# Attention sums over two pairs instead of four, index columns staged by ScalarE, pads on many rows

## The edit

Padding and sums go by 2 pairs (`SG2`) instead of 4: the bound on pairs becomes 996, which makes 42 chunks. Each accumulator takes two pairs, and each group of four has two additions to `acc`, with a tile number each; `half_done` counts halves where `mm_done` counted groups. TensorE loads two tile numbers for each group of four in `pick_er`. The index columns are copied by ScalarE two chunks ahead. Pads of the edge list get types 0, 5, 10, ... in place of 0, so that their table rows differ; unused token slots name token 29 p, where p is the partition, in place of 0.

```diff
@@ -22,7 +22,8 @@
 NB = -(-E // P)
 G = 4
 CH = 24
-MOSTPAIRS = (NB + NT - 1 + NT * (G - 1)) // G * G
+SG2 = 2
+MOSTPAIRS = (NB + NT - 1 + NT * (SG2 - 1)) // SG2 * SG2
 NCH = -(-MOSTPAIRS // CH)
 NPAIR = NCH * CH
 NGR = CH // G
@@ -201,7 +202,7 @@
         def _(g):
             g.memset(raw[:, 0, :, :], PAD_SRC).then_inc(filled, 1)
             g.memset(raw[:, 1, :, :], PAD_DST).then_inc(filled, 1)
-            g.memset(raw[:, 2, :, :], 0).then_inc(filled, 1)
+            g.iota(raw[:, 2, :, :], [[0, NRG], [5, P]], base=0, channel_multiplier=0).then_inc(filled, 1)
             g.memset(C.x[:, NT - 1, :], 0.0).then_inc(filled, 1)
             g.iota(C.iota[:, :], [[1, P]], base=0, channel_multiplier=0,
                    allow_small_or_imprecise_dtypes=True).then_inc(consts, 1)
@@ -250,9 +251,9 @@
             c.link(v.tensor_copy(endb[:, :], pcount[:, NT + 2:2 * NT + 2]))
             c.link(v.tensor_tensor(count[:, :], endb[:, :], firstb[:, 0:NT], ALU.subtract))
 
-            c.link(v.tensor_scalar(count[:, :], count[:, :], float(G - 1), None, ALU.add))
+            c.link(v.tensor_scalar(count[:, :], count[:, :], float(SG2 - 1), None, ALU.add))
             c.link(v.tensor_copy(icount[:, :], count[:, :]))
-            c.link(v.tensor_scalar(icount[:, :], icount[:, :], -G, None, ALU.bitwise_and))
+            c.link(v.tensor_scalar(icount[:, :], icount[:, :], -SG2, None, ALU.bitwise_and))
             c.link(v.tensor_copy(count[:, :], icount[:, :]))
             c.link(v.tensor_tensor_scan(offend[:, :], ones_t[:, :], count[:, :], 0.0, ALU.mult, ALU.add))
 
@@ -648,8 +649,9 @@
         exin_ready = sem("exin_ready")
         ex_ready = sem("ex_ready")
         scaled = sem("scaled")
-        mm_done = sem("mm_done")
         acc_done = sem("acc_done")
+        half_done = sem("half_done")
+        NH = G // SG2
         sc_ready = sem("sc_ready")
         ch0 = sem("dve_attn0")
         ch1 = sem("dve_attn1")
@@ -659,18 +661,22 @@
         ctx.callback(clear, nc, sems)
         block = ctx.enter_context(nc.Block())
 
+        def part(tab, k, n0, n):
+
+            if isinstance(k, int):
+                return tab[:, k * CH + n0:k * CH + n0 + n]
+            return tab[:, bass.ds(k * CH + n0, n)]
+
         @block.gpsimd
         def _(g):
             with g.Fori(0, NCH // 2) as i:
                 for u in range(2):
                     k = 2 * i + u
-                    g.wait_ge(mm_done, NGR * k + 2)
-                    g.tensor_copy(gidx[u][:, :], C.fidx[:, bass.ds(k * CH, CH)]).then_inc(idx_ready, 1)
                     g.wait_ge(idx_ready, k + 1)
                     for b in range(CH):
                         if b % (2 * G) == 0:
 
-                            g.wait_ge(mm_done, NGR * k + b // G + 2)
+                            g.wait_ge(half_done, NH * (NGR * k + b // G + 2))
                             g.nop(nofuse=True)
                         g.indirect_dma_start(gat[u][:, b, 0:FW], None, D.tab.rearrange("n (r f) -> (n r) f", f=FW),
                                              bass.IndirectOffsetOnAxis(ap=gidx[u][:, b:b + 1], axis=0)
@@ -708,6 +714,10 @@
                         last = a.activation(row, row, ACT.Copy, scale=ex[:, h, j:j + 1])
                 last.then_inc(scaled_act, 1)
 
+            def indices(k, u):
+
+                a.activation(gidx[u][:, :], part(C.fidx, k, 0, CH), ACT.Copy).then_inc(idx_ready, 1)
+
             def start(k):
 
                 act.wait_ge(sd_turned, k + 1)
@@ -718,7 +728,7 @@
                              prow[0:1, 0:4 * ROWS].rearrange("o (a b) -> o a b", b=CH), ACT.Copy
                              ).then_inc(rows_copied, 1)
 
-            def chunk(k, u, more):
+            def chunk(k, u, more, more2):
                 if more:
                     act.wait_ge(er_ready, k + 1)
                     copy(k + 1, 1 - u, 0)
@@ -730,6 +740,8 @@
                     copy(k + 1, 1 - u, 3)
                 act.wait_ge(exin_ready, k + 1)
                 a.activation(ex[:, :, :], exin[:, :, :], ACT.Exp).then_inc(ex_ready, 1)
+                if more2:
+                    indices(k + 2, u)
                 a.activation(gat[u][:, :, F:FW].rearrange("p b h -> p h b"), exin[:, :, :], ACT.Exp)
                 act.wait_ge(ex_ready, k + 1)
                 for n in range(NGR):
@@ -739,6 +751,8 @@
                 if more:
                     start(k + 1)
 
+            indices(0, 0)
+            indices(1, 1)
             act.sem_inc(hot_long, NGR)
             act.wait_ge(er_ready, 1)
             for n in range(NGR):
@@ -746,9 +760,9 @@
             start(0)
             with act.Fori(0, NCH // 2 - 1) as i:
                 for u in range(2):
-                    chunk(2 * i + u, u, True)
-            chunk(NCH - 2, 0, True)
-            chunk(NCH - 1, 1, False)
+                    chunk(2 * i + u, u, True, True)
+            chunk(NCH - 2, 0, True, False)
+            chunk(NCH - 1, 1, False, False)
 
         @block.vector
         def _(dve):
@@ -770,12 +784,6 @@
             dve.sem_inc(ers_ready, 1)
             dve.sem_inc(acc_done, 2)
             N1, N2, N3 = 3, 11, 4
-
-            def part(tab, k, n0, n):
-
-                if isinstance(k, int):
-                    return tab[:, k * CH + n0:k * CH + n0 + n]
-                return tab[:, bass.ds(k * CH + n0, n)]
 
             def one_hot(k, n):
 
@@ -838,12 +846,13 @@
 
                 def add(n):
 
-                    t = dve.value_load(part(C.tpi, k, G * n, 1), min_val=0, max_val=NT)
-                    dve.wait_ge(mm_done, NGR * (k + 2) + n + 1)
-                    if n:
-                        dve.wait_ge(acc_done, NGR * k + n + 2)
-                    tile = C.acc[:, bass.ds(t, 1), :].rearrange("p o f -> p (o f)")
-                    v.tensor_tensor(tile, tile, pacc[:, n % 2, 0:GW], ALU.add).then_inc(acc_done, 1)
+                    for j in range(NH):
+                        t = dve.value_load(part(C.tpi, k, G * n + SG2 * j, 1), min_val=0, max_val=NT)
+                        dve.wait_ge(half_done, NH * (NGR * (k + 2) + n) + j + 1)
+                        if n or j:
+                            dve.wait_ge(acc_done, NH * (NGR * k + n) + j + 2)
+                        tile = C.acc[:, bass.ds(t, 1), :].rearrange("p o f -> p (o f)")
+                        v.tensor_tensor(tile, tile, pacc[:, j, 0:GW], ALU.add).then_inc(acc_done, 1)
 
                 dve.wait_ge(rows_copied, k + 1)
                 lf, ff, df, dl = (rows[:, j, :, :] for j in range(4))
@@ -895,7 +904,7 @@
 
                 t0 = dve.value_load(part(C.tpi, k, 0, 1), min_val=0, max_val=NT)
                 dve.wait_ge(sc_ready, k + 1)
-                dve.wait_ge(acc_done, NGR * k + 2)
+                dve.wait_ge(acc_done, NH * NGR * k + 2)
                 tile = C.acc[:, bass.ds(t0, 1), :].rearrange("p o f -> p (o f)")
                 fv = prow[:, 400:400 + H]
                 c.link(v.tensor_tensor(tile[:, 0:F].rearrange("p (h d) -> p h d", h=H),
@@ -939,7 +948,7 @@
         def _(pe):
             t_ = nc.tensor
             pe.sem_inc(er_ready, 1)
-            pe.sem_inc(mm_done, 2 * NGR)
+            pe.sem_inc(half_done, 2 * NH * NGR)
 
             def turn(k, n):
 
@@ -953,10 +962,12 @@
             def pick_er(k, n):
 
                 at = k * CH + G * n
-                t = pe.value_load(C.tpi[0:1, at:at + 1] if isinstance(k, int) else C.tpi[0:1, bass.ds(at, 1)],
-                                  min_val=0, max_val=NT)
+                ts = [pe.value_load(C.tpi[0:1, at + j:at + j + 1] if isinstance(k, int)
+                                    else C.tpi[0:1, bass.ds(at + j, 1)], min_val=0, max_val=NT)
+                      for j in range(0, G, SG2)]
                 pe.wait_ge(copied, NGR * k + n + 1)
                 for j in range(G * n, G * n + G):
+                    t = ts[(j - G * n) // SG2]
                     last = t_.matmul(per[:, j // 16, (j % 16) * R * H:(j % 16 + 1) * R * H], hott[:, j, :],
                                      C.er[:, bass.ds(t, 1), :].rearrange("p o r -> p (o r)"),
                                      start=True, stop=True)
@@ -987,14 +998,16 @@
 
                 pe.wait_ge(scaled, NGR * k + n + 1)
                 pe.wait_ge(scaled_act, NGR * k + n + 1)
-                pe.wait_ge(acc_done, NGR * k + n + 1)
                 for j in range(G):
-                    last = t_.matmul(pacc[:, n % 2, 0:GW], hot[u][:, G * n + j, :],
-                                     gat[u][:, G * n + j, 0:GW], start=(j == 0), stop=(j == G - 1))
-                last.then_inc(mm_done, 1)
+                    if j % SG2 == 0:
+                        pe.wait_ge(acc_done, NH * (NGR * k + n) + j // SG2 + 1)
+                    last = t_.matmul(pacc[:, j // SG2, 0:GW], hot[u][:, G * n + j, :],
+                                     gat[u][:, G * n + j, 0:GW], start=(j % SG2 == 0), stop=(j % SG2 == SG2 - 1))
+                    if j % SG2 == SG2 - 1:
```

(5 more changed lines are left out.)

## The program it belongs to

```python
feat_all = jnp.einsum('ni,rhid->rnhd', inputs, conv_weights)
feat_src_e = feat_all[edge_type, edge_src]
feat_dst_e = feat_all[edge_type, edge_dst]
el = jnp.sum(feat_src_e * attn_l[edge_type], axis=-1)
er = jnp.sum(feat_dst_e * attn_r[edge_type], axis=-1)
e = jax.nn.leaky_relu(el + er, negative_slope=LEAKY_SLOPE)
m = jax.ops.segment_max(e, edge_dst, num_segments=N_NODES)
ex = jnp.exp(e - m[edge_dst])
denom = jax.ops.segment_sum(ex, edge_dst, num_segments=N_NODES)
alpha = ex / denom[edge_dst]
h = jax.ops.segment_sum(alpha[..., None] * feat_src_e, edge_dst, num_segments=N_NODES)
...
buf = jnp.zeros((E * CAP + 1, D), x.dtype).at[slot].set(x[tok_s])
```

## Where the time went without the edit

| what | value |
|---|---|
| median of 3 runs | 3162.26 us (3161.96 to 3177.89) |
| profiled execution | 3177.2 us, span 3175.5 us |
| busy: PE, DVE, ACT, POOL | 80%, 62%, 44%, 44% |
| gathers (L675) | 1056, 1036 ns mean, from 348.4 to 1794.2 us |
| sums (L992, two instructions a pair) | 2112, 442 ns mean |
| additions to `acc` (L846) | 264, 423 ns mean |
| scaling on VectorE (L836) | 264, 960 ns mean |

### One profiled run, no edit

The page is one execution under the profiler, slowest core; times in us unless marked ns, Lnnn a source line. Parts: engine busy times, 40 slices in busy tenths (PEclk is TensorE's granted clock), DMA queues, the critical chain, the costliest instruction groups (busy, mean ns, idle before and its releaser), DMA issues. The chain is left out here.

```text
span 3175.5 us, 60698 instructions
## 1 busy us (share of the span) xinstructions
PE 2547.0 (80%) x18773; PEld 2069.5 (65%) x18774; DVE 1970.1 (62%) x4043; ACT 1401.3 (44%) x3279; POOL 1391.8 (44%) x1453
## 2 busy tenths in 40 slices
PE   1999577878788787797879524999999975999883
PEld 1455366666667676676767424999999745888732
DVE  6767566666666666666666458888888463222147
ACT  0333243444434344343434228999999421222202
POOL 1000477777777777777777460000000064222160
PEclk9999688888888888887887766999999987999955
DMA  6343333333333333333334810000000016999731
GB/s 195 122 159 154 115 98 97 97 99 99 99 99 98 97 98 96 96 97 96 101 97 93 65 48 1 0 0 0 0 0 0 14 40 209 329 331 330 261 97 52
DMA packets 166709, 331.63 MB, mean 104 GB/s; under 512 B 27962, under 2 KB 110151, under 8 KB 162567
## 3 DMA queue, kind: packets, MB, share of 16 engines
q0 software_dynamic: 61488, 165.33, 20.6%
q1 hardware_dynamic: 84582, 146.34, 13.4%
q10 hardware_dynamic: 20592, 19.41, 1.8%
HBM read 268.42 MB, written 62.56 MB: 104 GB/s over the span
## 5 line engine op out<-in xcount | busy, mean ns | idle before, releaser
L675 POOL DMA_INDIRECT gat<-feature_table,gidx x1056 | 1094.2, 1036 | 344.0 <-issue 297.4
L992 PE MATMUL pacc<-gat,hot 128*128 128x261 f32 x2112 | 599.1, 442 | 1.8 <-DVE gat L836 1.8
L992 PEld LDWEIGHTS pacc<-gat,hot 128*128 128x128 f32 x2112 | 455.7, 223 | 84.2 <-DVE gat L836 2.1
L1470 PE MATMUL p_dense<-h_parts,adj 128*128 128x256 bf16 x3960 | 489.8, 273 | 1.3 <-ACT adj L1418 1.3
L1470 PEld LDWEIGHTS p_dense<-h_parts,adj 128*128 128x128 bf16 x3960 | 363.8, 98 | 39.9 <-ACT adj L1418 1.5
L1409 ACT ACTIVATE low_wide<-step_low 128x1024 bf16 (+1 forms) x352 | 372.9, 1060 | 8.2 <-DVEq L1392 8.2
L960 PE MATMUL per<-er,hott 128*128 x2112 | 293.4, 287 | 26.0 <-ACT hott L696 26.0
L960 PEld LDWEIGHTS per<-er,hott 128*128 128x128 f32 x2112 | 285.0, 208 | 37.5 <-issue 33.6
L1361 DVE TENSOR_TENSOR hot_low<-low_wide,iota_wide 128x1024 bf16<-128x1024 bf16 x352 | 241.2, 685 | 44.8 <-PE p_adj L1459 32.0
L708 ACT ACTIVATE gat<-gat,ex 128x64 f32<-128x64 f32 x1056 | 264.4, 335 | 0.0
L836 DVE TENSOR_TENSOR gat<-gat,ex 128x768 f32<-128x768 f32 x264 | 249.9, 960 | 1.9 <-ACT ex L732 0.3
(11 more groups left out here) (401 smaller groups left out, 4167.5 us busy)
## 6 DMA issues: line engine op xcount, KB each, us to landing
w<-in_L_gnn_w SPq DMA_DIRECT2D x176, 512.0 KB, 6.1
feature_table<-trow SPq DMA_DIRECT2D x30, 1040.0 KB, 3.9
gat<-feature_table,gidx POOLq DMA_INDIRECT x1056, 2.8
expert_rows<-yb ACTq DMA_DIRECT2D x88, 128.0 KB, 5.3
expert_rows<-zero_row ACTq DMA_DIRECT2D x15, 512.0 KB
token_rows<-x SPq DMA_DIRECT2D x6, 640.0 KB, 3.4
x_sb<-in_x SPq DMA_DIRECT2D x1, 3712.0 KB
out<-x_sb SPq DMA_DIRECT2D x5, 640.0 KB
```

The lines of the kernel that those rows point to most:

```text
L675: g.indirect_dma_start(gat[u][:, b, 0:FW], None, D.tab.rearrange("n (r f) -> (n r) f", f=FW), bass.IndirectOffsetOnAxis(ap=gidx[u][:, b:b ...
L992: last = t_.matmul(pacc[:, n % 2, 0:GW], hot[u][:, G * n + j, :], gat[u][:, G * n + j, 0:GW], start=(j == 0), stop=(j == G - 1))
L1470: last = t_.matmul(pd[:, u, 0:F], adj[u][:, hi, :], C.hp[:, hi, p, :], start=(hi == 0 and p == 0), stop=(hi == NHI - 1 and p == PARTS - 1))
```

## Expected

The prediction took the VectorE-TensorE chain to bound the attention loop at about 32.8 us a chunk over 42 chunks; 3162 - 61 (loop) - 18 (tail) - 5 (expert stage) = 3078 us, range 3030 to 3130.

## On the chip

Run time went up by 1.2%.

| | before | changed |
|---|---|---|
| median | 3165.13 us | 3204.23 us |
| ratio, 95% interval | | 1.0115 (1.0083 to 1.0146) |
| span of the profiled execution | 3175.5 us | 3202.7 us |
| chunks, first to last gather issued | 44, 348.4 to 1794.2 us | 42, 345.5 to 1830.6 us |
| time per chunk, from these | 32.9 us | 35.4 us |

The 27.2 us between the spans come out of the attention loop and its start. The stretch from first to last gather grew by 39.3 us (1485.1 against 1445.8), the loop's end became 9.0 us shorter (from the last gather to the next stage's first GpSimd instruction 46.9 us before, 37.9 us after), and the loop started 2.9 us earlier. From there to the end it is 1333.4 us before and 1333.2 after: no gain from the spread token slots shows.

A forecast was written before the change was run, and what follows sets the result against it.

The forecast's parts named there:

- The 3.3 us a chunk that VectorE waited for gathers: Attention loop: VectorE's wait for gathers before the change, 127.2 us over 38.5 chunks, expected to be used up.
- The stated way to a slower result: Attention loop: halved run-ahead and exposed register loads make 35.5 us a chunk, 3191 us in all; slower had chance 0.07.
- this slack: Attention loop: VectorE's waits, 3.3 us a chunk for gathers and 3.9 for sums, expected to be used up.
- the chain VectorE-TensorE: Attention loop: expected to set about 32.8 us a chunk, 42 chunks in 1378 us, 61 us less.
- The 3.9 us of waits for sums: Attention loop: VectorE's wait per chunk for sums, counted as slack because sums would come in earlier halves.
- six more register loads: Attention loop, TensorE: listed among the added work, with no time given.
- the priced term, 3 to 6 us a chunk with the additions: Attention loop, VectorE: six more additions a chunk, 0.42 us each, each with a register load of about 1 us where unhidden.
- The tail behind the last gather: End of the attention loop: spreading the single row read by pure padding gathers should return about 18 us.
- The expert stage: Expert stage: unused token slots read different rows per expert, counted as 5 us less.
- the 31.95 us of the sum: Attention loop: GpSimd's time per chunk if it stayed the bound, 42 chunks in 1342 us, 97 us less.
- the gain from the index copy: Attention loop, GpSimd: the copy leaves it, itself about 0.75 us a chunk net of the normal gap.

## Afterwards

### Why the prediction was wrong

It forecast 3078 us (3030 to 3130) with 0.88 for faster; the changed kernel took 3204.2 us, 1.15% slower.

**What held.** There are 42 chunks for 44, and the index copy left GpSimd. The gathers of the pads read separate rows and land within 9.8 us instead of 17.3. The 3.3 us a chunk that VectorE waited for gathers were used up, as forecast. The stated way to a slower result, a chain of 35.5 us a chunk by the halved run-ahead and exposed register loads, is what came (35.4); the reload of VectorE's loop was not among its reasons.

**The step that failed: "I expect this slack to be used up and the chain VectorE-TensorE to set about 32.8 us a chunk".** "This slack" are VectorE's waits, 3.3 us a chunk for gathers and 3.9 for sums, and "the chain" is the dependent loop of VectorE and TensorE. Without its waits for gathers the chain took an estimated 29.4 us a chunk before (32.7 less 3.3); in the changed kernel it takes 35.4 with hardly any. It grew by 6 us, and the prediction let it grow by little more than the 3.3 us. The 3.9 us of waits for sums were not there to be used (4.8 after), TensorE's register loads had no price in the sum, and the reload of VectorE's loop was not in it. 42 chunks at 35.4 us are longer than 44 at 32.9, by 39.3 us between first and last gather.

**Main cause: putting two tiles into a group of four lengthened the VectorE-TensorE chain until it, not GpSimd, set the pace.** Three things did it: a second register load per group on TensorE, sums and additions in halves (two pairs each), and a loop of VectorE so long that, where it lay, it was loaded anew at each turn. Two ways of shortening the chain show it. With TensorE back to one tile number per group and VectorE's loop moved by 104 instructions so that it is not reloaded, the changed kernel took 3096.5 us, 107.7 us less, 2.4% faster than before, with sums and additions still in halves; GpSimd then set the pace again. With whole groups summed again, which also shortens VectorE's loop so that it is not reloaded, and TensorE's two loads kept, it took 3076.6 us, 127.6 us less, 3.1% faster than before.

- *TensorE's register loads were named ("six more register loads") and given no price.* They open gaps of 0.86 us on average ahead of the er products (the products that pick each edge's destination term by tile number), 109 in 1260 us against 38. With them, TensorE's columns, which VectorE's scan for the running maxima waits for, begin 6.66 us behind the turned one-hots on average instead of 4.77. With the loop not reloaded, taking the second load out gave 103.4 us (3199.9 to 3096.5).
- *The reload was not foreseen.* VectorE's loop grew from 258 to 355 instructions; at each turn it stood still about 3.6 us, and five 8 KB instruction packets were fetched. Taken out alone it gave 4.3 us (3204.2 to 3199.9), which is within the scatter between runs; with the register loads gone it gave 66.1 (3162.6 to 3096.5).
- *Neither shows its price alone, because they lie side by side.* At the head of a chunk the scan needs VectorE's own work and TensorE's columns. With the reload out, VectorE waited for the columns 80.7 us instead of 17.3; with the loads out alone (42 us gained), TensorE waited 46.4 us for VectorE, every second chunk.
- *The halves cost too.* The prediction let the 3.9 us a chunk that VectorE waited for sums shrink when sums come in halves; they did not: 171.0 us in 35.5 chunks are 4.8. With whole groups summed again and the register loads of TensorE kept, the kernel took 3076.6 us, 123 us below the one with only the reload out, or about 2.5 us a chunk by the steady windows (35.2 to 32.7). By the same windows and the remaining wait for gathers the register loads are worth an estimated 4.1 us (35.2 to 32.8 less 1.7). The gaps themselves account for about half of that (101.2 us in 35.8 chunks against 28.5 in 38.4, 2.1 us a chunk); the rest is not traced, and the granted clock of these windows also differs, 0.86 with the loads and 0.90 without. So the chain had several excess terms. With the reload out, removing either the second load or the halves brings it near GpSimd's pace, so these gains are not to be added.
- *VectorE's register loads were the priced term, 3 to 6 us a chunk with the additions.* One load for both additions gave only 26 us against the kernel with the reload out, because VectorE waited for the columns instead (108.1 us against 80.7). What they cost where TensorE is not late, no run shows.

**Smaller terms.** The tail behind the last gather gave 9.0 us net instead of 18. The pads themselves gave 12.1, as VectorE no longer waited for them (25.4 us in two waits before), and the longer chain took 3.1 back; with the second load and the reload out, the tail was 33.5 us against 46.9 before, 13.4 less. The expert stage gave 0.2 us; no run shows the 5 of the sum. GpSimd's pace was not the 31.95 us of the sum either: in the run with the second load and the reload out its own work came to 32.6 us a chunk. Its gathers took 1.057 us each (974.97 us in 922 instructions) with a gap of 0.30 behind, against about 1.03 before, which ate the gain from the index copy; why they took longer is not shown.

Left open: how much of the half groups' cost is the halved run-ahead and how much the added additions; no run separates them. TensorE's wait for an emptied accumulator, 4.0 us a chunk, also stood in the run where GpSimd set the pace again (154.3 us in 38.4 chunks), so by itself it did not hold the kernel up.

### What to carry to other kernels

When a change takes work from the engine that sets the pace, sum the other engines' dependent loop without its waits for that engine, add every new instruction to it, register loads and waits included, and compare it with the new pace; the slack is spent once, by all additions together. Where two engines meet at one wait, a cost on one side is hidden by a cost on the other, so undo suspects in pairs before calling one innocent. Look at the size of an engine's loop and at the page's instruction queue: packets that recurred at each turn came here with waits that had no releaser.

### What was not expected of the hardware

VectorE's loop of 355 instructions was fetched anew at each turn when 231 instructions lay ahead of it in its program (121 instruction packets in the execution) and not when 335 did (27 packets). A loop of 295 instructions behind the same 231 was not fetched anew either (25 packets): position and length decided together. And a register load that nothing on its engine hides showed as gaps of 0.7 to 0.8 us on TensorE with one load a group, and of up to 1.4 us, 0.86 on average, with two; a group of er products behind one took 1.07 us at a granted clock of 0.96.
